# Moving the second batch's query split ahead of the first attention

### What is the reference?

```
x = x + attention(ctx, ctx, layernorm(x)) @ w_out + b_out
scores[b, h, q, k] = query[b, q, h] . key[b, k, h]      # softmax over 512 keys, times values
```

### What does the change do?

VectorE's split of the second batch's queries moves from the third step of the first attention (after the step's first maximum) to just before the attention. It reads the transposed rows directly from bank 7 instead of from ScalarE's copy, which goes, with its semaphore and the two waits on it. On TensorE one of the seven filler matmuls ahead of the second batch's transpose moves behind it.

```
@@ ScalarE, before the first attention
-            act.wait_ge(s.xn_turned, 2)
-            act.copy(lnT[:, 0:SQ], bank(7)[:, 0:SQ]).then_inc(s.q0_copied, 1)
             attention(0)
@@ VectorE, attention(a)
-                        if a == 0 and step == 2 and part == 0:
-                            dve.wait_ge(s.q0_copied, 1)
-                            split_rows(Qparts[:, :, SQ:T], lnT[:, 0:SQ], rest[:, 0:SQ], None, 'q_split')
@@ VectorE, before the first attention
             split_rows(Kparts[:, :, SK:NK], ctxT[:, SK:NK], rest[:, 0:SK], None, 'k_split')
             batch_normalised(0, 1)
+            dve.wait_ge(s.xn_turned, 2)
+            split_rows(Qparts[:, :, SQ:T], bank(7)[:, 0:SQ], rest[:, 0:SQ], None, 'q_split')
             attention(0)
@@ TensorE, attention_cross(a)
-                        if a == 0 and step == 2 and slot == 0:
-                            pe.wait_ge(s.q0_copied, 1)
@@ TensorE, before the first attention
             pe.wait_ge(s.ld_ctxT, 16)
-            keep_busy(7, 6)
+            keep_busy(6, 6)
             turn_rows(0, 1, bank(7))
+            keep_busy(1, 6)
             pe.wait_ge(s.q_split, NPART)
```

More of the change, by code:

```diff
@@ L220, in bankb @@
             return ps[:, b, :].bitcast(BF16)
-        names = """q0_copied ld_const ld_x ld_x1 ld_ctxT ld_ctxT1 ld_ctx ld_cols ld_rows sel_ready ld_onesel ld_zero rows_zero ld_wa ld_wb ld_fc1 ld_fc2
+        names = """ld_const ld_x ld_x1 ld_ctxT ld_ctxT1 ld_ctx ld_cols ld_rows sel_ready ld_onesel ld_zero rows_zero ld_wa ld_wb ld_fc1 ld_fc2
             ld_w12 ld_w3s ld_b12 ld_w2 ld_wd ld_w3 ld_idx ld_w13 ld_w2e
```

### Where does the old version spend its time?

The page is one execution under the profiler, slowest core; times in us unless marked ns, Lnnn a source line. Parts: engine busy times, 40 slices in busy tenths (PEclk is TensorE's granted clock), DMA queues, the critical chain, the costliest instruction groups (busy, mean ns, idle before and its releaser), DMA issues.

```text
span 546.9 us, 9203 instructions
## 1 busy us (share of the span) xinstructions
PE 488.9 (89%) x3318; PEld 301.6 (55%) x3318; DVE 355.3 (65%) x912; ACT 310.1 (57%) x531; POOL 75.1 (14%) x188
## 2 busy tenths in 40 slices
PE   4879998999979998798977599999999967898997
PEld 2334456998934444443744235555655645556987
DVE  6777746575798772397335747777698457545664
ACT  6547786564416778148356279887677405554331
POOL 5121120100011110000081000000043212000000
PEclk9979999999999999999999799999999977999999
DMA  4649601024424000000000000000000150000000
GB/s 136 204 134 309 289 2 35 1 64 123 114 62 164 2 1 1 1 1 0 2 0 0 2 0 0 1 2 2 1 1 2 20 212 0 1 1 2 2 11 10
DMA packets 11756, 26.17 MB, mean 48 GB/s; under 512 B 2144, under 2 KB 7136, under 8 KB 11072
## 3 DMA queue, kind: packets, MB, share of 16 engines
q1 hardware_dynamic: 11712, 25.59, 14.3%
HBM read 22.44 MB, written 3.15 MB: 47 GB/s over the span
## 4 chain that ended last, share of the span: by engine, by line
PE 71%; DVE 16%; issue 5%; ACT 5%; POOL 1%; DMA 1%; SPq 0%; DVEq 0%; ACTq 0%; POOLq 0%
PE ps L1775 5%; PE ps L2104 5%; PE ps L2092 5%; PE ps L1983 5%; PE ps L1994 5%; PE ps L1861 5%; PE ps L2009 5%; PE ps L1949 4%; DVE mxs L998 4%; PE ps L1757 4%; PE ps L2066 2%; PE ps L1961 2%; PE ps L1786 2%; PE ps L1876 1%; PE ps L2053 1%
## 5 line engine op out<-in xcount | busy, mean ns | idle before, releaser
L638 ACT ACTIVATE PR<-ps 128x1024 f32<-128x1024 f32 x80 | 77.4, 977 | 46.0 <-PE ps L1757 21.7
L998 DVE TENSOR_REDUCE mxs<-ps 128x1 f32<-128x512 f32 x128 | 81.9, 683 | 21.9 <-PE ps L1775 20.6
L1775 PE MATMUL ps<-Kst,Qst 84*128 84x512 bf16 x128 | 49.9, 394 | 9.6 <-DVE mxs L998 7.0
L1124 DVE TENSOR_REDUCE nm<-ps 128x1 f32<-128x512 f32 x64 | 41.1, 684 | 22.1 <-PE ps L1983 21.7
L682 ACT COPY PR<-ps 128x512 f32<-128x512 f32 x64 | 37.9, 595 | 21.9 <-PE ps L1994 21.9
L690 ACT ACTIVATE Qst<-ps,nm 128x512 f32<-128x512 f32 x64 | 45.5, 711 | 2.7 <-DVE nm L1124 2.7
L1757 PE MATMUL ps<-Qst,Kst 84*128 84x256 bf16 x256 | 46.7, 278 | 0.1
L470 POOL TENSOR_SCALAR ve<-mv 128x2 f32<-128x2 f32 (+1 forms) x14 | 3.4, 241 | 310.4 <-DVE mv L1181 173.5
L1994 PEld LDWEIGHTS ps<-const_t,Qst 128*128 128x128 f32 x256 | 27.5, 140 | 26.6 <-DVE Qst L1104 14.4
L722 ACT ACTIVATE PR<-ps,cols_t 128x256 f32<-128x256 f32 x64 | 26.5, 471 | 23.4 <-PE ps L2092 23.0
L1994 PE MATMUL ps<-const_t,Qst 128*128 128x128 f32 x256 | 35.4, 280 | 3.0 <-DVE Qst L1104 2.0
(11 more groups left out here) (395 smaller groups left out, 894.4 us busy)
## 6 DMA issues: line engine op xcount, KB each, us to landing
Kst<-k_rows SPq DMA_DIRECT2D x48, 96.0 KB
FC<-in_fc SPq DMA_DIRECT2D x2, 2048.0 KB, 13.0
Qst<-q_rows SPq DMA_DIRECT2D x48, 48.0 KB
FC<-in_w SPq DMA_DIRECT2D x1, 2048.0 KB, 7.8
k_rows<-REP SPq DMA_DIRECT2D x12, 128.0 KB, 2.5
REP<-in_w SPq DMA_DIRECT2D x1, 1536.0 KB, 6.6
q_rows<-REP SPq DMA_DIRECT2D x20, 64.0 KB, 2.0
FC<-in_w2e SPq DMA_DIRECT2D x1, 1024.0 KB, 9.9
```

Source lines behind the costliest of these rows:

```text
L638: act.activation(PRg[:, g % 2, u * 1024:u * 1024 + width], bank(3 + 2 * (n % 2), 2)[:, 0:width], ACT.Exp, scale=scale).then_inc(s.p_ready, 1)
L998: i = dve.tensor_reduce(m[:, u // 4, u % 4:u % 4 + 1], bank(n % 2), AX_X, ALU.max)
L1775: pe.matmul(bank(n % 2), Qst[0:ROWS_A, b, h, q0:q0 + P], Kst[0:ROWS_A, b, h, :], start=True, stop=True).then_inc(s.smax_ready, 1)
```

### How long did it take before?

| | before |
|---|---|
| median time of the runs | 548.57 us |
| profiled execution: time / span | 548.99 / 546.9 us |
| TensorE matmul busy | 488.9 us (89%) |
| VectorE busy | 355.3 us (65%) |
| ScalarE busy | 310.1 us (57%) |
| GpSimd busy | 75.1 us (14%) |
| mean granted TensorE clock | 0.972 |
| chain that ended last: TensorE / VectorE | 71% / 16% |

### Did it help?

The edit saved 0.94% of the run time.

The changed kernel took 545.74 us (median of 20 runs, 541.38 to 548.16), the kernel before 550.2 us (median of 20, 546.56 to 554.52). The ratio of the two is 0.9906 with a 95% interval of 0.9877 to 0.9935: 5.2 us saved (550.2 x 0.0094), between 3.6 and 6.8 us. It is not the quotient of the two medians, which are 4.5 us apart (0.9919). The ratios leave out executions more than 1.5% above the fastest of their kernel: none here, and in the experiments four of 25 of the kernel before and two of ten with the split's work put back, of which one was traced. The profiled execution took 545.94 us, its span is 543.9 us, its mean granted clock 0.975 (before 0.972).

A forecast was written before the change was run, and what follows sets the result against it. It took the first attention's early steps as bound by TensorE and VectorE feeding each other through two banks. Terms: 548.6 - 5.4 + 0.1 = 543.3 us; it predicted 543.4 us, range 541.8 to 546.0.

The forecast's parts named there:

- Where the time went: First attention, third step: the split between the first two maxima idles TensorE 2.46 us, then 6.77 us at clock 0.50.
- Two terms: Third step: the split costs its own 2.6 us plus slow matmuls, 6.77 us of work taking about 3.4, perhaps 4 us.
- Size of the sum: Third step: the point at 38.86 us would be reached at about 33.3 to 33.8 us, 5.1 to 5.6 us saved.
- 0.1 us for delayed maxima: First attention's start: the sum adds 0.1 us; the moved split was to delay the maxima by 0.3 us at worst.
- The new place is nearly free: Before the first attention: a split of about 2.0 us fits VectorE's 2.87 us idle time, ending near 17.3 us.
- The way to the other side: First two steps: late split, longer TensorE pause, low clock costing 4 to 5 us; about 549 us; within 1%: 0.53.
- The gain lasts to the end: After the third step: later steps hang on TensorE and VectorE in turn, weights go out earlier, so the gain lasts.

### Why was the prediction right?

The forecast was a gain that hovers at 1%; measured was a ratio of 0.9906 (0.9877 to 0.9935), 545.74 us against 550.2 us in 20 runs each. The forecast time, 543.4 us, is 2.3 us short: it started from three runs of the kernel before (548.57 us), and the median of 20 was 1.6 us longer. Its steps one by one:

- **Where the time went.** The main cause is that the split no longer stands between two maxima of the third step of the first attention. There VectorE's split kept both score banks unread, TensorE stood idle for 2.46 us, and its granted clock then fell to 0.50 for 6.77 us. With the split moved, TensorE is busy for all of the 3.99 us in which it had paused, the clock stays at 1.00, and the bias addition at the head of the fourth step comes at 34.25 instead of 40.18 us. When the same five operations were put back into the old place in the changed kernel, on other data, the idle time of 2.46 us and the half clock came back and the bias addition went to 40.18 us; the kernel took 550.0 us, ratio 0.9987 (0.9937 to 1.0037). So neither the earlier query rows nor the missing copy on ScalarE made the gain.
- **Two terms.** The forecast put the split's own 2.6 us on the pause and some 3 us on the half clock (6.77 us of work done in 3.4 to 4 us). With the split left in place and eleven filler matmuls in the pause, the clock stayed at 1.00 and the stretch from the first maximum to the bias addition took 19.50 us, against 22.70 without them and 16.88 in the changed kernel. The clock is 3.20 us of the stage's gain, the pause 2.62 us; the remaining 0.11 us is an earlier first maximum.
- **Size of the sum.** 5.1 to 5.6 us were expected for the stage, 5.93 us were found. The forecast's own terms (work resumed at 29.63 us and done in 3.4 to 4 us) end at 33.0 to 33.6 us, not at the 33.3 to 33.8 us that it wrote, and so give 5.2 to 5.8 us. It had added waits for banks to the work done at full clock ("perhaps 4" us); the trace has hardly any, since ten maxima follow each other in 6.80 us. Its 0.1 us for delayed maxima came out as 0.11 us the other way. The trace also shows that the old place had cost VectorE more than its work: the split took 2.6 us there and 2.00 us in the new one.
- **What one trace could not show.** The half clock was priced from a single trace, where it lasted 6.77 us. In a second trace of the kernel before, and in the one with the five operations put back, it lasted 17 us, and the old place had then cost 9.1 to 9.2 us by the next normalisation instead of 5.8 us. So the stage's gain differs between executions, and that the measured 5.2 us fall so close to the forecast's 5.3 us is in part luck.
- **The new place is nearly free.** The end of the split was forecast at about 17.3 us and came at 17.33 us; no maximum was delayed. With all seven filler matmuls left ahead of the second batch's transpose it ended at 17.60 us and the stage was as long, so the moved filler decides nothing.
- **The way to the other side** was a longer pause of TensorE ahead of the first block and a low clock in the first two steps. It did not come: the pause was 0.60 us (1.20 us before), the clock was 1.00 from 17.07 to 28.10 us, and even a pause of 1.74 us, with the fillers left in front, did not bring it down.
- **The gain lasts to the end.** This step was not quite what the single trace shows: 5.93 us at the fourth step are 3.02 us at the stores. Two later stretches at half clock (158.86 to 162.27 and 295.39 to 298.80 us) lie between; over the first the lead falls by 1.42 us. They do not need the change: a second trace of the kernel before was at half clock over the same work of the second attention and lost the same 1.4 us, and near 305 us it was low as well. The measured 5.2 us (3.6 to 6.8) hold both the forecast 5.3 us and the stage's 5.93 us.

What stays open: the totals of the kernels with fillers in the pause (548.66 us, ratio 0.998, 0.9946 to 1.0013) and with the fillers left in front (547.21 us, 0.9966, 0.9929 to 1.0003) gained less than their stage shows: 3.4 us (40.18 - 36.79) and 5.5 us (40.18 - 34.66) of 550 us would be ratios of 0.994 and 0.990, 0.001 and 0.003 below the intervals. The plain medians come nearer to the stage (548.66 and 547.21 us against 551.4 us are 0.995 and 0.992). The low-clock stretches of the later layers are a candidate: the traced execution with fillers in the pause was at 0.50 for 3.41 us in the second attention and for 6.83 us near 296 us and issued its stores 1.42 us behind the first trace of the kernel before, the one with the fillers left in front had only the first of these and issued them 5.84 us ahead. That they make the difference between the medians is not shown. Neither is how often the half clock behind the old place lasts 17 us; four of the ten runs with the five operations put back took over 553 us, and none of the ten with fillers in the pause over 551 us.

### What carries over to other kernels?

A few operations on the engine that frees the banks cost more than their length: price the pause of TensorE and the granted clock behind it separately, from a windows view of both stretches, and from more than one trace, since the second price varied by over 3 us here. Look for an idle stretch of that engine ahead of the stage that is long enough for the work (2.87 us for 2.00 us here), and move the work there. Where it can't be moved, filler matmuls in the pause kept the clock and gave 3.2 of the 5.8 us of the stage, but check the total, which did not follow here.

### What did the runs show of the hardware?

- Behind the pause of 2.46 us in the third step the granted clock fell in all three traces that have it, at the restart or up to about 1 us after it: over the pause it was still 0.99 or 1.00, and the first blocks ran at full speed in the second trace of the kernel before (0.39 us for the block at 31.78 us) and with the work put back (0.39 us at 32.58 us), while in the first trace the block at 32.09 us took 0.61 us. Elsewhere it fell within a pause: in the first trace of the kernel before TensorE paused for 3.92 us until 309.76 us, and the clock was 0.50 from 308.48 us on.
- The length of a pause did not settle whether the clock fell. A pause of 1.74 us ahead of the first attention was followed by no fall, one of 1.71 us in the second attention by 0.50 from 2.1 us behind it in the changed kernel and by none in the first trace of the kernel before; one of 2.22 us near 294 us likewise.
- How long the clock stays low behind the pause of 2.46 us varies: 6.77 us in the first trace of the kernel before, and in the second, with TensorE busy for 17.03 of them, 17.07 us (32.47 to 49.54 us; windows of that execution, from TensorE's restart on):

```profile
31.78:32.47 0.69, 0.69 (x4) 0.33 (x5) 0.69 (x2) 0.00 (x0) 0.00 (x0) 1.00 0.36 95
32.47:49.54 17.07, 17.03 (x79) 6.65 (x77) 9.24 (x14) 9.05 (x9) 1.95 (x9) 0.50 0.78 233
```

- The same 256-column copy on VectorE took 1.01 us in the old place and 0.29 us in the new one. In the old place GpSimd copied the context's values at the same time (29.96 to 31.16 us), and the copy ended at 31.31 us, 0.15 us behind it; with the work put back it again took 1.01 us and ended 0.15 us behind the same GpSimd copy (31.80 and 31.65 us). The Trainium skill, "SBUF — State Buffer", section "Who interferes with whom", says that a VectorE copy in a mode with two ports and a GpSimd instruction exclude each other for the whole instruction. The trace agrees in that the copy ended only when GpSimd's had; in which mode it ran no trace shows.
- In the changed kernel a GpSimd operation (L502) that takes 0.23 us elsewhere took 0.78 us at 34.24 us, beside VectorE's bias addition of 0.68 us.
